# A relational graph layer: the short block transposed and spread, the tails' one-hots in one instruction

### What does this kernel compute?

```python
# x [625,512], src/dst/edge_type [20625], W_rel [16,512,512], b_rel [16,512]
def layer(input, heads, tails, rel, W_self, b_self, W_rel, b_rel):
    h_self = input @ W_self.T + b_self
    H_all = jnp.einsum('rod,nd->rno', W_rel, input) + b_rel[:, None, :]
    msg_to_heads = H_all[rel, tails]
    msg_to_tails = H_all[rel + R, heads]          # R = 8
    agg = segment_sum(msg_to_heads, heads, N) + segment_sum(msg_to_tails, tails, N)
    return relu(h_self + agg)
out = layernorm(x + layer(x, ...), axis=-1)
```

### What was edited?

VectorE makes the six one-hots of a unit's tails in one instruction (in the first seven units still one by one), and has an order of its own (DVE_STEPS). TensorE's relations 1 to 4 are written out, and P2 is rearranged. The short block's sum is kept transposed: bank[SHORT] holds, for four groups of 128 output columns, 128 x 113, so each 512-column product becomes four of 113 columns with H as the weights. These are put between the products of blocks 1 to 3. The self product of the block is made in the same form. In the last relation the block is transposed back with an fp32 identity, and it is finished third instead of second.

```diff
...
 LASTP = N - (NB - 1) * P
-ENDS = [0, NB - 1] + list(range(1, NB - 1))
+SHORT = NB - 1
+ENDS = [0, 1, SHORT] + list(range(2, NB - 1))
 LAST = ENDS[-1]
...
-P2 = [("a", 0), ("h", 0), None, ("h", 1), ("a", 1), None, ("h", 2), None, ("h", 3), ("a", 2), ("h", 4), None,
-      ("a", 3), ("h", 5), None, ("h", 6), ("a", 4), None, ("h", 7), None]
+P2 = [("a", 0), ("h", 0), ("a", 1), ("h", 1), None, ("h", 2), ("a", 2), ("h", 3), None, None, None, ("h", 4),
+      ("a", 3), ("h", 5), None, ("h", 6), ("a", 4), ("h", 7), None, None]
+DVE_STEPS = [("h", 0), ("a", 0), ("h", 1), ("a", 1), ("h", 2), ("h", 3), ("a", 2), ("h", 4), ("h", 5), ("a", 3),
+             ("h", 6), ("h", 7), ("a", 4)]
 SORTED_AT = QUADS
...
             pool.memset(before_m[0:1, :], -1.0).then_inc(const_done, 1)
+            pool.memset(identity[:, :], 0.0).then_inc(const_step, 1)
+            pool.wait_ge(const_step, 6)
+            pool.affine_select(out=identity[:, :], in_=identity[:, :], compare_op=ALU.not_equal, fill=1.0,
+                               base=0, pattern=[[1, P]], channel_multiplier=-1).then_inc(identity_done, 1)
             reg = rounds_loop(pool)
             def late_low(rnd, k, odd, i):
...
                     late_high(rnd, k, odd, 0)
+                    unit(1)
                     for j in range(4):
                         t_high(rnd, k, odd, j)
-                    unit(1)
                     late_high(rnd, k, odd, 1)
+                    unit(2)
                     next_w((0, 1))
-                    unit(2)
                     next_w((2, 3))
...
                 def keep(m):
+                    if m == SHORT:
+                        return
                     act.wait_ge(fin_step, fin_at(rnd, "y", m))
...
                 nc.scalar.activation(b_h2[:, 0:HALF], bank[LAST][:, HALF:D], ACT.Copy).then_inc(half_in, 1)
+                act.wait_ge(short_mm, rnd + 1)
+                nc.scalar.activation(acc[:, SHORT, :], bank[SHORT][:, :], ACT.Copy).then_inc(acc_ev, 1)
                 for m in ENDS[:-1]:
...
             def take_self(m):
                 dve.wait_ge(h_mm, m + 1)
+                if m == SHORT:
+                    dve.wait_ge(bself_t_in, 16)
+                    step(v.tensor_scalar(bself_t[:, :], bself_t[:, :], H_SCALE, None, ALU.mult))
+                    for c in range(KD):
+                        rows = slice(c * P, (c + 1) * P)
+                        last = v.tensor_scalar(acc[:, m, rows], bank[m][:, rows], bself_t[:, c:c + 1], None, ALU.add)
+                    last.then_inc(h_t, 1)
+                    return
                 v.scalar_tensor_tensor(acc[:, m, :], bself, H_SCALE, bank[m][:, :], ALU.mult, ALU.add)\
...
                 last.then_inc(placed_done, 1)
-            def one_hots(U, u_local, par):
+            def one_hots(U, u_local, par, one_by_one=False):
                 dve.wait_ge(a_mm, U * 2 + 1)
...
                                 ALU.is_equal)
-                for j in range(T):
-                    c = u_local * T + j
-                    last = v.tensor_scalar(oht[:, par, j, :], iota1[:, 0:TW], edges[:, 1, ds(c, 1)], None,
+                if one_by_one:
+                    for j in range(T):
+                        c = u_local * T + j
+                        last = v.tensor_scalar(oht[:, par, j, :], iota1[:, 0:TW], edges[:, 1, ds(c, 1)], None,
+                                               ALU.is_equal)
+                else:
+                    last = v.tensor_tensor(oht[:, par, :, :], iota1[:, 0:TW].unsqueeze(1).to_broadcast([P, T, TW]),
+                                           edges[:, 1, ds(u_local * T, T)].unsqueeze(2).to_broadcast([P, T, TW]),
                                            ALU.is_equal)
...
                     if n in HOT_AT:
-                        one_hots(rnd * UPR + HOT_AT[n], HOT_AT[n], HOT_AT[n] % 2)
+                        one_hots(rnd * UPR + HOT_AT[n], HOT_AT[n], HOT_AT[n] % 2, one_by_one=True)
                     if n == SORTED_AT - 1:
...
                     up = (1 + par) % 2
-                    for what, j in filter(None, P2):
+                    for what, j in DVE_STEPS:
                         if what == "a":
...
                     dve.wait_ge(out_mm, rnd * (NB + 1) + i + 1)
-                    v.scalar_tensor_tensor(y[0:rows, m, :], bank[m][0:rows, :], 0.0, xs[0:rows, m, :],
+                    sums = bank[m] if m != SHORT else b_a[0]
+                    v.scalar_tensor_tensor(y[0:rows, m, :], sums[0:rows, :], 0.0, xs[0:rows, m, :],
                                            ALU.max, ALU.add).then_inc(fin_step, 1)
...
                 nc.tensor.matmul(b_warm[:, 0:P], zeros[:, 0:P], zeros[:, 0:P], start=True, stop=True)
+            def short_self(k, xh, wh):
+                for c in range(KD):
+                    last = nc.tensor.matmul(bank[SHORT][:, c * P:(c + 1) * P],
+                                            whl[:, 1, wh, k * D + c * P:k * D + (c + 1) * P],
+                                            XT[:, k, xh, SHORT * P:NP], start=(k, xh, wh, c) == (0, 0, 0, 0),
+                                            stop=(k, xh, wh, c) == (KD - 1, 1, 0, KD - 1), skip_group_check=True)
+                return last
             for k in range(KD - 1):
...
                             pe.wait_ge(x_hi, 3)
+                        if m == SHORT:
+                            short_self(k, xh, wh)
+                            continue
                         nc.tensor.matmul(bank[m][:, :], XT[:, k, xh, m * P:(m + 1) * P],
...
                 for xh, wh in ((0, 0), (0, 1), (1, 0)):
+                    if m == SHORT:
+                        last = short_self(k, xh, wh)
+                        continue
                     last = nc.tensor.matmul(bank[m][:, :], XT[:, k, xh, m * P:(m + 1) * P],
...
                 def made_for(i):
-                    return i - SLOTS // 2 if isinstance(i, int) and i >= SLOTS // 2 else None
+                    return i - SLOTS // 2 if i >= SLOTS // 2 else None
                 def h_step(k, odd, j):
...
                     last.then_inc(g_mm, 1)
+                def short_product(lhs, slot, kb, hl, c, stop=False):
+                    return nc.tensor.matmul(bank[SHORT][:, c * P:c * P + LASTP],
+                                            Hb[:, slot, kb, hl, c * P:(c + 1) * P],
+                                            lhs[:, kb, SHORT * P:N], start=False, stop=stop,
+                                            skip_group_check=True)
                 def relation(i, slots, par, single=None, first=False, last_h=False):
...
                         lhs = (AT, A)[d][par]
-                        if d == 0 and s % 2 == 0:
+                        late = first and d == 0
+                        if s % 10 == (4 if late else 2):
+                            short = iter([(kb, hl, c) for kb in range(NB) for hl in range(2) for c in range(KD)])
+                            if d == 0:
+                                if first:
+                                    pe.wait_ge(acc_in, rnd * NB + NB)
+                                pe.wait_ge(t_in[SHORT], rnd * (R * 16) + i * 16 + 16)
+                        if d == 0 and s % 2 == 0 and nb != SHORT:
                             if first:
...
                             pe.wait_ge(t_in[nb], rnd * (R * 16) + i * 16 + 16)
-                        for kb in ((0, 1, 2), (3, 4))[s % 2]:
+                        for kb in ((0, 1, 2), (3, 4))[s % 2] if nb != SHORT else ():
                             for hl in range(2):
...
                                     bank[nb][:, :], lhs[:, kb, nb * P:(nb + 1) * P],
-                                    Hb[:, ds(slots[d], 1), kb, hl, :].rearrange("p a d -> p (a d)"),
-                                    start=False, stop=False, skip_group_check=True)
+                                    Hb[:, slots[d], kb, hl, :], start=False, stop=False, skip_group_check=True)
+                                if nb > late:
+                                    for of in islice(short, 2 if late else 1 + (hl == kb % 2)):
+                                        short_product(lhs, slots[d], *of)
                         if last_h and s == 10 + LAST * 2 + 1:
...
                                         stop=(d, kb, hl) == (1, NB - 1, 1), skip_group_check=True)
+                            if nb == ENDS[0]:
+                                if d == 0:
+                                    pe.wait_ge(t_in[SHORT], rnd * (R * 16) + i * 16 + 16)
+                                else:
+                                    last.then_inc(out_mm, 1)
+                                for kb in range(NB):
+                                    for hl in range(2):
+                                        for c in range(KD):
+                                            last = short_product((AT, A)[d][par], slots[d], kb, hl, c,
+                                                                 (d, kb, hl, c) == (1, NB - 1, 1, KD - 1))
```

(24 more changed lines are left out.)

### Where does the old version spend its time?

One profiled execution on the slowest core, in us unless ns is written; L12 is line 12 of the kernel. 1 busy time (PEld: TensorE's weight loads), 2 busy tenths in 40 slices (PEclk: granted clock), 3 DMA queues, 4 the chain that ended last, 5 costly groups with the idle time before them and its releaser, 6 DMA issues.

```text
span 439.2 us, 8773 instructions
## 1 busy us (share of the span) xinstructions
PE 428.7 (98%) x2510; PEld 238.9 (54%) x2510; DVE 323.8 (74%) x706; ACT 212.0 (48%) x453; POOL 225.7 (51%) x209
## 2 busy tenths in 40 slices
PE   8999999999999999998999999999999999999995
PEld 5445554555455455545665665565565566566544
DVE  4998889888989997787847766676774776765144
ACT  5477767776776557133523522432352352153433
POOL 5147667666762003925539726744852973675200
PEclk9999999999999999999999999999999999999999
DMA  8844232233123327213302322312031141921011
GB/s 277 290 73 110 96 123 39 107 98 121 47 100 104 119 46 154 33 28 64 107 17 45 120 31 39 110 30 51 17 112 29 41 126 17 157 30 31 15 46 73
DMA packets 38037, 35.96 MB, mean 82 GB/s; under 512 B 30335, under 2 KB 30716, under 8 KB 35950
## 3 DMA queue, kind: packets, MB, share of 16 engines
q1 hardware_dynamic: 32942, 30.66, 27.9%
q10 hardware_dynamic: 2592, 4.72, 3.6%
q0 software_dynamic: 2464, 0.11, 0.5%
HBM read 27.54 MB, written 1.38 MB: 66 GB/s over the span
## 4 chain that ended last, share of the span: by engine, by line
PE 87%; DVE 9%; issue 2%; DVEq 1%; ACT 1%
PE bank L1175 30%; PE bank L1335 28%; PE bank L1311 13%; DVE oh L1022 7%; PE bank L1359 5%; PE bank L1216 5%; PE bank L1196 2%; PE bank L1239 2%; PE bank L1247 1%; PE bank L1185 1%; DVE t L959 1%; PE bank L1203 1%; DVE oh L1017 1%; DVE acc L940 0%; ACT acc L670 0%
## 5 line engine op out<-in xcount | busy, mean ns | idle before, releaser
L1335 PE MATMUL bank<-Hb 128*128 (+1 forms) x700 | 164.7, 379 | 0.0
L1175 PE MATMUL bank<-whl,XT 128*128 128x512 f16 x600 | 141.7, 378 | 0.0
L1335 PEld LDWEIGHTS bank<-Hb 128*128 128x128 f16 x700 | 68.2, 98 | 65.2
L1022 DVE TENSOR_SCALAR oh<-iota,edges 128x210 f16<-128x210 f16 x240 | 99.1, 481 | 0.0
L565 POOL DMA_INDIRECT table<-code_i,table_at x76 | 75.7, 996 | 43.7 <-issue 43.7
L1175 PEld LDWEIGHTS bank<-whl,XT 128*128 128x128 f16 x600 | 56.5, 97 | 55.5
L491 POOL TENSOR_TENSOR Hb<-t,Hb 128x512 f32 (+1 forms) x30 | 34.7, 1156 | 94.1 <-ACT Hb L684 94.1
L684 ACT ACTIVATE Hb<-t 128x512 f32 (+1 forms) x30 | 18.9, 630 | 114.4 <-DVE t L959 59.5
L1017 DVE TENSOR_TENSOR oh<-iota,edges 128x768 f16<-128x768 f16 x40 | 48.8, 1219 | 29.1 <-PE bank L1216 29.1
L497 POOL TENSOR_TENSOR whl<-wf,whl 128x512 f16<-128x512 f32 x28 | 36.3, 1318 | 35.0 <-ACT whl L661 34.8
L1080 DVE TENSOR_TENSOR Hb<-bank,Hb 128x512 f16<-128x512 f32 x50 | 34.5, 691 | 14.6 <-ACT Hb L756 14.4
(11 more groups left out here) (112 smaller groups left out, 450.9 us busy)
## 6 DMA issues: line engine op xcount, KB each, us to landing
wf<-in_w_dram SPq DMA_DIRECT2D x16, 1024.0 KB
bias<-in_b_dram ACTq DMA_DIRECT2D x17, 256.0 KB, 3.3
table<-code_i,table_at POOLq DMA_INDIRECT x76
wf<-in_w_dram SPq DMA_DIRECT2D x2, 512.0 KB, 7.1
acc<-in_xt_dram SPq DMA_DIRECT2D x1, 1024.0 KB, 5.7
Hb<-in_x_dram SPq DMA_DIRECT2D x1, 1024.0 KB
out_dram<-Hb SPq DMA_DIRECT2D x4, 256.0 KB
Hb<-in_xt_dram SPq DMA_DIRECT2D x3, 320.0 KB, 5.0
```

The lines of the kernel that those rows point to most:

```text
L1022: last = v.tensor_scalar(oht[:, par, j, :], iota1[:, 0:TW], edges[:, 1, ds(c, 1)], None, ALU.is_equal)
L1175: last = nc.tensor.matmul(dest[:, :], XT[:, k, xh, m * P:(m + 1) * P], whl[:, wslot, wh, k * D:(k + 1) * D], start=(k, xh, wh) == mm[0] an ...
L1335: last = nc.tensor.matmul(bank[nb][:, :], lhs[:, kb, nb * P:(nb + 1) * P], Hb[:, ds(slots[d], 1), kb, hl, :].rearrange("p a d -> p (a d)") ...
```

### How fast was the old version?

| | |
|---|---|
| median of 3 runs | 440.88 us (440.31 to 440.90) |
| profiled execution | 440.94 us, span 439.2 us |
| TensorE busy | 428.7 us, 98%; granted clock 0.998 |
| VectorE busy | 323.8 us, 74% |
| ScalarE, GpSimd busy | 212.0 us, 225.7 us |
| products of the relations (L1335) | 700, 164.7 us busy, mean 379 ns |
| their weight loads (L1335) | 700, 68.2 us busy, mean 98 ns |
| tails' one-hots (L1022) | 240, 99.1 us busy, mean 481 ns |
| share of the chain that ended last | PE 87%, DVE 9%, issue 2% |

### What happened to the run time?

New time over old: 0.9847, so faster.

The changed kernel takes 433.99 us in the median of 4 runs (433.59 to 434.31), the kernel before 440.81 us beside it; the ratio is 0.9847 (95% interval 0.9830 to 0.9864), so 6.8 us or 1.5% faster. The profiled spans are 439.2 and 432.2 us.

A forecast was written before the change was run, and what follows sets the result against it. TensorE was taken to bound the seven middle relations, its only sizeable wait there for VectorE's evictions. Sum: 440.9 - 3.0 (waits) - 2.6 (short block) - 0.3 (loop) + 0.7 (transposes) + 0.3 (small work) = 436.0 us, range 433.0 to 439.6.

The forecast's parts named there:

- Why six instructions are slow and one isn't: VectorE's six one-hots of a unit's tails: claimed 1.2 us to 3.9 us, the latter where GpSimd works beside it.
- The one instruction of 1260 elements: VectorE's tails: claimed about 1.5 to 3 us at the rate of the heads' one-hots, shrinking only the long case.
- The short block: TensorE, each relation: 20 products of 512 columns become 80 of 113 at 50 ns; 0.32 us each, 2.6 us in all.
- The transposes: Four fp32 transposes on TensorE in the last relation: claimed to cost 0.4 to 0.9 us, 0.7 us in the sum.
- The 0.3 us for small work at the start: Some small VectorE and GpSimd work at the start, claimed to cost 0.3 us.
- the waiting that is removed: TensorE's waits for VectorE to evict Strassen steps: 3.7 us in 6 waits falling to about 0.7, 3.0 us gained.
- the 0.3 us for the loop: Written-out relations on TensorE: claimed to save 0.3 us of issue before its products.
- The remaining wait: TensorE's waiting for VectorE evictions after the change: claimed about 0.7 us left of 3.7 us.
- The new order: Takes step 7 before the last one-hots and step 0 before the next; counted within the 3.0 us gain.
- The feared way to slower: 640 short products each show a 98 ns weight load: about 464 us; 57 ns cancels the gain. Slower overall: chance 0.07.

### Why was the prediction right, and where a step missed?

The time was forecast as 436.0 us with a range of 433.0 to 439.6 us; it is 433.99 us, inside it, and faster as forecast. The gain was 6.8 us where the sum said 4.9 us.

**The main cause.** TensorE stood still for 5.9 us in relations 1 to 6, waiting for VectorE to take a Strassen step out of its bank. In relations 2 to 6, 3.9 us of it, VectorE was late because of the tails' one-hots, and the one instruction ends this: put alone into the kernel before, it takes the time from 440.22 us to 437.23 us (ratio 0.9934), and the relations from 37.0 us to 36.09 us, where 36.11 us is what the products alone need. In relation 1 it does not help alone: 2.2 us of waiting against 2.0 us before. The other 3.2 us of the gain came from the short block and the new order together, as told below.

**Why six instructions are slow and one isn't.** As forecast, it is GpSimd beside them: alone the six take 1.19 us, beside GpSimd's subtractions up to 5.39 us in the kernel before (3.9 us was forecast as the worst) and 6.85 us in the changed kernel with the six one by one. With GpSimd's subtractions left out, that last kernel falls from 457.35 us to 432.24 us, and the mean of a short instruction from 601 to 279 ns. The one instruction of 1260 elements took 1.46 us at the least and up to 2.53 us (1.5 to 3 us forecast). From the changed kernel:

```profile
189.35 2.53 DVE L1056 TENSOR_TENSOR oh<-iota,edges 128x1260 f16<-128x1260 f16 x1
...
255.35 1.46 DVE L1056 TENSOR_TENSOR oh<-iota,edges 128x1260 f16<-128x1260 f16 x1
...
255.62 2.21 POOL L508 TENSOR_TENSOR Hb<-t,Hb 128x512 f32 x1 [2.70 <-ACT Hb L701]
```

It loses 1.07 us, about one instruction of GpSimd's (1.16 us where that one loses nothing), not six. In the last two rows VectorE began first, and there GpSimd's instruction took 2.21 us in place of 1.16. GpSimd pays in turn, its busy time rising from 225.7 to 262.3 us, but no wait of TensorE for GpSimd's results shows up. By the Trainium skill, SBUF — State Buffer, "Who interferes with whom", VectorE and GpSimd share a pair of ports; where both need it (VectorE in a two-port mode, or with two inputs from SBUF while GpSimd reads there), it is locked for a whole instruction, and the one that issues second blocks until the other is through. The trace agrees: a short VectorE instruction loses 0.94 us on average ((6.85 - 1.19) / 6) beside GpSimd instructions of 1.12 us. The change also goes from an instruction with a scalar to one with two tensors, and no run here parts the two. But the heads' one-hots of 768 elements, of the second kind, lose as much (0.94 us alone, up to 1.88 us in the kernel before), so in these traces the loss goes by the instruction and not by its elements.

**The short block.** Forecast: 50 ns for each product of 113 columns with weights of its own, 0.32 us in each relation. Measured: 40 in 2.00 us, and 35.77 us for a relation of the changed kernel against 36.09 us in the kernel with the one instruction alone, 0.32 us. The weight loads hide, although the profile gives each of them 98 ns: that is a duration, and forty of them began within 2.2 us, so they overlap. By the Trainium skill, TensorE: Matmul & The Clock Gate, "LDWEIGHTS (loading the stationary operand)", a load of 128 columns would take 128 / 1.2 = 107 ns; forty such loads one after another would be an estimated 4.3 us. The measurement, 2.00 us for forty products with their loads, decides against reading that figure as the distance between loads.

**The transposes** were put at 0.4 to 0.9 us, with 0.7 us in the sum, and took 0.44 us, the low end; the last relation gains nothing net. The 0.3 us for small work at the start did not show.

**The step that failed: the waiting that is removed.** Forecast: 3.7 us of waits falling to 0.7, 3.0 us gained. In fact 5.9 us fell to 1.55 us, 4.3 us gained. Two things were mis-sized. An idle time in the trace begins at the modelled end of a pipelined product, about 0.16 us after the next one could have started: a wait shown as 0.49 us was 0.65 us from start to start. And waits shown as "issue" (0.3 us in two rows) hid four pauses of 0.3 us ahead of the fourth step in relations 1 to 4. The prediction gave them to the hardware loop and expected 0.3 us from writing it out. Written out alone, the kernel takes 440.28 us against 440.22 us and the pauses stay; with the one instruction and the loop kept they are gone. They were late evictions by VectorE. The long one-hots were read as 3.9 us, while those ahead of the second step took 4.35 us in the kernel before.

So the sum adds up as follows: 4.3 us of waiting in place of 3.3 us (3.0 and the 0.3 us for the loop), 2.2 us of short form less transposes in place of 1.9 us, nothing for the small work in place of a loss of 0.3 us, and 0.35 us at the start that is within the scatter; in all about 6.9 us (6.8 us by the medians) in place of 4.9 us. All four differences lie on the same side, and the range of 433.0 to 439.6 us was wide enough for them.

**The remaining wait was put too low** (0.7 against 1.55 us). It lies in relation 1, where ScalarE and VectorE pass the four sums of x back and forth and a unit's eviction on ScalarE comes behind the last. The traces show why it starts so late. In the changed kernel GpSimd is at work until 193.01 us, and beside it the one instruction takes 2.53 us (from 189.35 us) and the first of the sums 1.75 us. With the six one by one, all else as changed, GpSimd is through at 187.75 us, the six take 1.19 us and the first sum 0.68 us, and this wait is gone; with the six one by one and GpSimd's subtractions left out relation 1 takes 35.78 us as the others do. So here the long instruction is what costs, since it meets GpSimd where six short ones did not.

**The new order** was credited with part of the 3.0 us, as VectorE takes steps ahead of one-hots. Its gain is not additive. The changed kernel with its six one-hots one by one takes 457.35 us; with the one instruction, the new order and the short block in the old form it takes 437.92 us, no better than the one instruction in the old order (437.23 us). But the transposed short block needs it: in the old order, with all else changed, the kernel takes 439.36 us, relations 2 to 4 take 36.12 us against 35.77 us, and relation 1 waits 3.3 us. The short block's own places in the list are empty now, and the old list has the fourth step behind one of them: it follows the third by 2.58 us, its wait included, where it was 3.47 us with the block in its old form. The 3.2 us between 437.23 and 433.99 us thus come from the short form and the order together, and from neither alone. Which of the three lists (TensorE's, VectorE's, ScalarE's) does it no run shows, as all were put back at once.

**The feared way to slower,** 98 ns for each short product (464 us), did not occur: two products of 120 columns took 0.10 us in the kernel before, and the 113 columns behaved as they did. The prediction's own figures for it are a little off: 640 products at 98 ns instead of 50 add 30.7 us to its 436.0 us, which makes 466.7 us; and the gain of the short block is cancelled at 54 ns each (34.6 us / 640), not at 57.

### What carries over to other kernels?

Where VectorE and GpSimd work side by side, as here, count VectorE's instructions, not their elements: each can lose a whole instruction of GpSimd's (1.1 us here), so one long instruction (1.46 to 2.53 us) beats six fast ones (1.19 to 6.85 us) even if it is slower alone. Measure waits of TensorE from start to start of neighbouring products, against the same stretch without a wait, and look for VectorE behind an "issue" too. When products are moved or removed, the list of what stands between dependent steps must be laid out anew, as here neither the shorter products nor the new list brought anything without the other.

### What did the runs show of the hardware?

- Six short VectorE instructions took 1.19 us alone and up to 6.85 us beside GpSimd at work; one instruction for the same 1260 elements took 1.46 to 2.53 us.
- In the changed kernel with the one-hots one by one, four waits of 3.1 us on TensorE were each followed by a stretch of lower granted clock, one of them 0.56 over 2.7 us and then 0.50, the lower level of 1.2 GHz. From the start of its twelve products to the next product it was 2.37 us (242.39 to 244.76 us) where 1.31 us is usual, and 1.7 us were lost until the next step. A wait of 2.86 us in the same kernel left the clock at 1.00, and so did one of 3.16 us in the traced run of the changed kernel with the old order. The ten runs of that last kernel spread from 437.5 us (granted clock 0.998) to 440.75 us (0.992). The Trainium skill, TensorE: Matmul & The Clock Gate, "What's actually happening", gives two states of the clock, 1.2 and 2.4 GHz; the 2.37 us against 1.31 us agree, with part of the twelve at the higher.
- Products of 113 columns with a new weight load each ran 50 ns apart, forty in a row.
